# Embedding tables split over two load pieces, with deeper raw and shallower cast rings, in a recommendation-model tower

## The diff under test

A raw table is loaded by two DMAs, one of partitions 0 to 111 and one of partitions 112 to 124, and the wait for it counts both. The ring of raw tables (and low parts) has five slots in place of four, the ring of high parts two in place of three. After lookup n ScalarE casts table n + 2 in place of n + 3. VectorE makes the low part of table n + 1 before it builds the one-hot columns of lookup n + 1, where before it made the low part of n + 2 behind them.

```diff
+EVEN_PARTS = ROW_PARTS // 16 * 16
-HIGH_RING = 3
-LOW_RING = 4
+HIGH_RING = 2
+LOW_RING = 5

+        def load_table(eng, n, i):
+            of = onehot_tables[i].rearrange("(p c) d -> p c d", c=CHUNKS)
+            for at in (slice(0, EVEN_PARTS), slice(EVEN_PARTS, ROW_PARTS)):
+                eng.dma_start(table_raw[at, n % LOW_RING], of[at]).then_inc(raw_landed[n % LOW_RING], 16)

         # sync, load_raw(n)
                 if n >= LOW_RING:
                     sp.wait_ge(accumulated, FILL[LOOKUP_STEPS[n - LOW_RING]] + 1)
-                sp.dma_start(table_raw[0:ROW_PARTS, n % LOW_RING],
-                             onehot_tables[i].rearrange("(p c) d -> p c d", c=CHUNKS)
-                             ).then_inc(raw_landed[n % LOW_RING], 16)
+                load_table(sp, n, i)
...
             load_raw(3)
+            load_raw(4)

         # scalar
             def table_high_part(n):
-                act.wait_ge(raw_landed[n % LOW_RING], landings(LOW_RING, n))
+                act.wait_ge(raw_landed[n % LOW_RING], 2 * landings(LOW_RING, n))
                 if n >= HIGH_RING:
                     act.wait_ge(accumulated, FILL[LOOKUP_STEPS[n - HIGH_RING]] + 1)
...
-            for n in range(1, HIGH_RING):
-                table_high_part(n)
+            table_high_part(1)
             for kind, x, y in ORDER:
                 if kind == "lookup":
                     n = lookup_number(x, y)
                     if n + 1 < len(LOOKUP_STEPS) and not follows_layers(n + 1):
                         act_chunk(n + 1)
                     looked_up(x, y)
-                    if n + HIGH_RING < len(LOOKUP_STEPS):
-                        table_high_part(n + HIGH_RING)
+                    if n + 2 < len(LOOKUP_STEPS):
+                        table_high_part(n + 2)

         # vector
             build(0)
-            for n in range(HIGH_RING - 1):
-                table_low_part(n)
+            table_low_part(0)
             for kind, x, y in ORDER:
                 if kind == "lookup":
                     n = lookup_number(x, y)
-                    if n + 1 < len(LOOKUP_STEPS) and not follows_layers(n + 1):
-                        build(n + 1)
-                    if n + HIGH_RING - 1 < len(LOOKUP_STEPS):
-                        table_low_part(n + HIGH_RING - 1)
+                    if n + 1 < len(LOOKUP_STEPS):
+                        table_low_part(n + 1)
+                        if not follows_layers(n + 1):
+                            build(n + 1)
```

More of the change, by code:

```diff
@@ L581, in output @@
                 act.dma_start(out[:, b * BLOCK:(b + 1) * BLOCK], y_sb[:]).then_inc(out_landed, 16)
-            act.dma_start(table_raw[0:ROW_PARTS, 0], onehot_tables[0].rearrange("(p c) d -> p c d", c=CHUNKS)
-                          ).then_inc(raw_landed[0], 16)
+            load_table(act, 0, 0)
             table_high_part(0)
```

## What the kernel has to compute

```python
e = jnp.stack([tbl_0[ids[:, 0]], ..., tbl_25[ids[:, 25]]], axis=1)          # 2048 x 26 x 128
all_emb = jnp.concatenate([r_bottom_output[:, None, :], e], axis=1)         # 2048 x 27 x 128
gram = jnp.einsum('bfd,bgd->bfg', all_emb, all_emb)
z = gram[:, triu_i, triu_j]                                                 # 2048 x 351
h = jnp.concatenate([z, r_bottom_output], axis=1)                           # 2048 x 479
h = jnp.maximum(h @ W_top1 + b_top1, 0.0)                                   # 512
h = jnp.maximum(h @ W_top2 + b_top2, 0.0)                                   # 256
y = h @ W_top3
```

## Baseline

| | |
|---|---|
| time, median of 3 runs | 556.47 us (546.01 to 559.02) |
| the profiled execution | 547.01 us, span 545.2 us |
| mean granted TensorE clock in it | 0.909 |
| TensorE matmul busy | 414.5 us, 76% |
| VectorE busy | 270.4 us, 50% |
| ScalarE busy | 193.0 us, 35% |
| GpSimd busy | 283.0 us, 52% |
| 16 DMA engines, all kinds, mean rate | 107 GB/s |

### Profiler output for the unedited kernel

The page is one execution under the profiler, slowest core; times in us unless marked ns, Lnnn a source line. Parts: engine busy times, 40 slices in busy tenths (PEclk is TensorE's granted clock), DMA queues, the critical chain, the costliest instruction groups (busy, mean ns, idle before and its releaser), DMA issues.

```text
span 545.2 us, 6222 instructions
## 1 busy us (share of the span) xinstructions
PE 414.5 (76%) x2200; PEld 337.6 (62%) x2200; DVE 270.4 (50%) x570; ACT 193.0 (35%) x352; POOL 283.0 (52%) x270
## 2 busy tenths in 40 slices
PE   0977568893973989897394598989798498998097
PEld 0665468882952966685383496768587386687064
DVE  4776715793651353397173145259747336315041
ACT  2445625264315213344352231236543430331011
POOL 5777877787774675537506566553714367000000
PEclk9999869998985899999699699999979799999579
DMA  5565663165475311235345621123537311001500
GB/s 154 178 200 183 205 187 93 45 175 171 105 189 167 102 53 40 75 86 164 117 101 163 174 68 49 39 74 117 180 110 173 92 51 51 6 0 28 133 1 0
DMA packets 24498, 58.60 MB, mean 107 GB/s; under 512 B 7394, under 2 KB 9442, under 8 KB 23924
## 3 DMA queue, kind: packets, MB, share of 16 engines
q1 hardware_dynamic: 15882, 40.37, 24.3%
q0 software_dynamic: 8448, 17.32, 12.5%
q10 hardware_dynamic: 138, 0.52, 0.3%
HBM read 52.63 MB, written 5.55 MB: 107 GB/s over the span
## 4 chain that ended last, share of the span: by engine, by line
PE 63%; DMA 24%; ACT 5%; DVE 4%; issue 2%; SPq 1%; ACTq 0%
PE gram L442 25%; DMA table_raw<-in_tbl 21%; PE acc L412 10%; PE acc L413 9%; PE acc L447 5%; PE acc L449 4%; PE turned L424 4%; PE acc L448 4%; DMA row_number<-in_row_numbers 1%; DVE pairs_lo L666 1%; PE acc L486 1%; ACT features L523 1%; DMA square<-products 1%; DVE products L512 1%; ACT distance L542 1%
## 5 line engine op out<-in xcount | busy, mean ns | idle before, releaser
L395 POOL DMA_INDIRECT rows<-in_tbl,index x264 | 282.3, 1069 | 179.0 <-PE turned L424 99.8
L442 PE MATMUL gram<-features 128*128 128x104 f32 x1024 | 139.4, 296 | 52.1 <-ACT features L523 49.9
L442 PEld LDWEIGHTS gram<-features 128*128 128x128 f32 x1024 | 135.0, 212 | 58.5 <-ACT features L523 54.0
L412 PE MATMUL acc<-onehot,table_hi 125*128 125x512 f32 x304 | 130.3, 429 | 49.2 <-ACT onehot L547 30.0
L512 DVE COPY products<-gram 26x208 f32<-26x208 f32 x192 | 71.1, 370 | 127.7 <-PE gram L442 125.8
L639 DVE TENSOR_SCALAR onehot<-wanted,row_number 125x512 fp32r<-125x512 int32 x266 | 112.3, 488 | 28.8 <-DMA wanted<-in_onehot_ids 11.9
L413 PE MATMUL acc<-onehot,table_lo 125*128 125x512 f32 x304 | 125.3, 412 | 0.0
L412 PEld LDWEIGHTS acc<-onehot,table_hi 125*128 125x128 f32 x304 | 60.4, 199 | 68.8 <-ACT onehot L547 36.2
L536 ACT CAST table_hi<-table_raw 125x1024 fp32r<-125x1024 f32 x38 | 39.9, 1049 | 116.9 <-DMA table_raw<-in_tbl 116.9
L626 DVE TENSOR_TENSOR table_lo<-table_raw,table_hi 125x1024 fp32r<-125x1024 f32 x38 | 46.5, 1224 | 45.8 <-ACT table_hi L536 45.7
L413 PEld LDWEIGHTS acc<-onehot,table_lo 125*128 125x128 f32 x304 | 60.7, 200 | 12.5
(11 more groups left out here) (38 smaller groups left out, 216.4 us busy)
## 6 DMA issues: line engine op xcount, KB each, us to landing
table_raw<-in_tbl SPq DMA_DIRECT2D x37, 500.0 KB
wanted<-in_onehot_ids SPq DMA_DIRECT2D x38, 256.0 KB, 9.5
square<-products SPq DMA_DIRECT2D x16, 338.0 KB
rows<-in_tbl,index POOLq DMA_INDIRECT x264, 3.8
bottom<-in_xT SPq DMA_DIRECT2D x4, 256.0 KB, 3.4
w_raw<-in_w SPq DMA_DIRECT2D x1, 1024.0 KB, 16.5
pairs<-square SPq DMA_DIRECT2D x4, 156.0 KB
pairs<-square SPq DMA_DIRECT2D x4, 144.0 KB
```

The source lines that it names most:

```text
L395: pool.indirect_dma_start(out=rows[:, t % ROWS_RING, f, :], out_offset=None, in_=gathered[f], in_offset=bass.IndirectOffsetOnAxis(ap=index ...
L412: pe.matmul(to, table_hi[0:ROW_PARTS, n % HIGH_RING, c, :], of, start=(c == 0), stop=False)
L442: last = pe.matmul(gram[:, n % 2, i // BANK_GROUPS, at:at + WIDE], of.rearrange("d s f -> d (s f)"), of[:, :, 1:SLOTS], start=True, stop=True)
```

## A guess before measuring

Bound by table-load latency: 115.6 us of waits leave, 44 us of lookups replace them, leaving 71; 8 us go to new waits. From 547 us profiled that makes 484, and 486 us for a median, range 462 to 514.

## On the chip

The edit saved 12.7% of the run time.

The changed kernel takes 481.09 us (median of 10 runs, 477.29 to 485.9), the kernel before 552.18 us beside it. The ratio is 0.8726, 95% interval 0.868 to 0.877: 12.7% faster. The profiled execution of the changed kernel took 480.98 us with a span of 479.2 us, 66.0 us less than the 545.2 us of before.

A forecast was written before the change was run, and what follows sets the result against it.

The forecast's parts named there:

- the latency of the table loads: Where the change acts: table loads hold 115.6 us, 21.2% of the 545.2 us span, in pieces of 12.1 to 19.5 us.
- three lookups cover about 13 us, just more than the 12.3 us of a load: Table loads: issued three lookups before the cast's wait, at 4.4 us a lookup, they should land in time.
- 125 partitions are spread badly over the DMA engines and 112 well: Table loads: 500 KB take over 12 us, 256 KB over 128 partitions 3.4 us, so the two pieces should land sooner.
- 115.6 us of table waits: ScalarE's waits for raw tables in the chain: nearly all of the 115.6 us should leave it.
- 44 us of lookups: TensorE lookups still to do in the eight wait pieces, 5.5 us a piece, take the place of 44 us of wait.
- 8 us to be given back: New waits, for the ids and the shorter distance from cast to low part to product, cost 8 us.
- The ids: New wait for the ids of a lookup, 9.5 us to land in a ring of three; part of the 8 us.
- the shorter way from cast to low part to product: New wait from the shorter distance between these steps of a lookup; part of the 8 us.
- The other side: Lookups: serial cast, low part, columns make about 6 us each, costing 20 us; kernel 570 us; slower by over 2%: 0.03.

## Afterwards

### Why the prediction was right

**The outcome.** 486 us was predicted, 462 to 514; 481.09 was measured. Main cause: ScalarE, which runs in order, stood still for raw tables that came too late, for 116.9 us in 32 waits, and TensorE with it, which waited 79.9 us for ScalarE's copies of the features and one-hot columns. After the change the two waits are 2.5 and 15.9 us. The loads came too late for two reasons, in the long run of lookups for want of rate, in the short runs for want of time ahead; the pieces help with both, the rings and the order with the second. Tables loaded in pieces of 112 and 13 partitions, and nothing else changed, took 494.56 us where the kernel before took 550.84; the rings and the order without the pieces took 494.38. Together, 481.09. Each alone gave 56 us, both 71: they overlap for the most part, since both take away the same wait.

**What bound the kernel.** The prediction took the latency of the table loads for the bound, in the chain as pieces of 12 to 19 us. That held in the three later blocks, whose lookups come in runs of four to six with dot products between. With whole loads, these blocks fell from 194.2 us to 156.4 with a table asked for two lookups ahead of the wait in place of one (casts two ahead, two high parts and the low part in front came with it), and to 146.1 with three, where only a slot was added. In the first block, nine lookups on end, more time ahead bought nothing: with three lookups of distance and whole loads it took 47.5 us, before 44.7, at the same 0.58 DMA share and 192 to 193 GB/s, and the ids issued there landed in 15.6 us in place of 9.4. What was short there was rate, and only the pieces moved it, to 31.6 us at 236 GB/s. The step "three lookups cover about 13 us, just more than the 12.3 us of a load" was wrong twice: at the measured 3.91 us a lookup they cover 11.7 us, and the 12.3 us was taken for fixed, though the waits for loads in the same chain went up to 19.5 us. It did no harm because the pieces came with it.

**The pieces.** That 125 partitions are spread badly over the DMA engines and 112 well was inferred from 256 KB landing in 3.4 us where 500 KB took over 12. That comparison was weak, and here the prediction was lucky: the 3.4 us is the median of four transfers, three of which ran where no table was being loaded. The one that ran among the table loads, issued at 34.8 us, took 13.1 us for the same 256 KB over 128 partitions. The conclusion holds all the same. With pieces of 115 and 10 partitions, as many transfers of nearly the same sizes as with 112 and 13, the first block took 49.9 us in place of 32.3. The counts of small packets fit 5 engines for 125 partitions and 16 for 112; the engines themselves were not seen.

**The sum.** 115.6 us of table waits were to leave the chain, 44 us of lookups to take their place, and 8 us to be given back, for 63.6 us of the span. Measured were 66.0. Of these the lookups of the four blocks gave 64.7 us, so 50.9 of the 115.6 us were taken by something else, where the prediction had 44 + 8 = 52; how the 50.9 us split was not measured. That the total came so close is in part luck, for smaller terms that were not in the sum nearly cancel: the first result comes 5.5 us earlier, 4.6 us are saved in the other stretches, and 8.8 us are lost behind the first block.

**The new waits.** The ids were named, and they are there: 7.2 us and 6.1 us in the chain, both right behind the stores of the products. The other one that was named, the shorter way from cast to low part to product, is not: VectorE waits 2.1 us in all for casts. The one that was not named is GpSimd. Between the first two blocks its gathers run without a pause, and with faster lookups TensorE reaches their rows too soon and waits 10.3 us for them. Off the path before, they now make up 24% of the chain, and from 4 to 158 us nothing else is in it but the 0.3 us from each gather to the next. So by the chain, still faster lookups in the first two blocks would not end the kernel sooner; that was not tried.

**The other side.** A pace of 6 us for a lookup, from cast, low part and columns one after the other, was the way to a slower kernel. (Its 570 us is little more than 547 plus the 20 us, and so gives the saved waits no worth at all.) It did not come: the pace of the first block is 32.3 / 8 = 4.0 us, because the low part in front lets the columns of the next lookup follow while TensorE is still at the one before. With the low part put back behind the columns the pace was 49.0 / 8 = 6.1 us and the kernel took 510.05 us, so the mechanism exists, and the order of those two steps is what avoids it. Even then the kernel stayed faster than before.

### What to carry to other kernels

Before a ring is deepened, look whether the stretch is short of time or of rate. Look at the transfers beside it in a long steady stretch: if more prefetch only makes them land later (here 9.4, 13.5, 15.6 us) and leaves the pace as it is, a slot more will not help there. The mean DMA share can look harmless meanwhile (0.58 here). Then look at the partition count of the load: here cutting 125 partitions into 112 and 13 cost half a microsecond more of issue (0.76 us for the two, 0.28 us for the one) and alone gave 56 of the 71 us, while 115 and 10 left the first block as slow as it was. When cast, split and product are moved closer together, put the short step that the next product needs first in front of the long one that its columns need one by one: the other order cost 29 us here. And after a wait is gone, look what the chain is made of now; here it was the gathers, in which nothing had been changed.

### What the runs showed of the hardware that was not expected

- Whole table loads also hold up the other transfers. The ids are 256 KB over 128 partitions in every kernel. They land in a median of 9.5 us before, 11.4 us with the rings alone and 11.2 us with pieces of 115 and 10, but in 4.5 to 5.0 us with pieces of 112 and 13. The 1 MB of weights lands in 16.5 us before, 22.2 us with the rings alone and 7.5 us after.
- GpSimd's gathers take longer to issue while VectorE works on a lookup, and not because the DMA engines are full. In the changed kernel a gather takes 0.94 us at the median, and 1.10 at most, when VectorE does nothing in its first 0.94 us (80 of them), a mean of 1.24 us beside the building of one-hot columns (43), and a mean of 1.59 us beside the making of a low part (43). With the DMA engines full and VectorE idle, from 144.5 to 150 us, they still take 0.94 to 0.95 us. So VectorE's denser work in the lookups makes the gathers slower (15 in the 28 us from 20 to 48 us, 19 before), and these are what the chain now goes through. Three gathers (start us, us): the first beside a low part that VectorE began at 21.99 us, the second beside one-hot columns, the third with VectorE idle; then the stretch without VectorE, with its five busy times (VectorE is the third), granted clock, DMA share and GB/s:

```profile
22.11 2.02 POOL L401 DMA_INDIRECT rows<-in_tbl,index  x1 [0.30 <-issue]
24.43 1.28 POOL L401 DMA_INDIRECT rows<-in_tbl,index  x1 [0.30 <-issue]
...
146.60 0.95 POOL L401 DMA_INDIRECT rows<-in_tbl,index  x1 [0.30 <-issue]
...
144.50:150.00 5.50, 3.71 (x24) 3.09 (x23) 0.00 (x0) 2.24 (x5) 4.28 (x5) 0.97 1.06 254
```

- Behind the four stores of the products the issue of a table load on SyncE takes longer: before the change 1.8 us in place of 0.28, in the changed kernel up to 2.6 us for its two pieces in place of 0.76, and with the pieces alone 4.48 us once.
